# A vision tower with attention and experts: head, left-over groups, expert tile and sums in another order

## The chip, the cores and the metric

The kernel runs on one core of one Trainium2 chip. A core has five engines that run side by side, each through its own list of instructions in order: TensorE (PE, matmuls and transposes), VectorE (DVE), ScalarE (ACT), GpSimd (POOL) and SyncE (SP). They meet through semaphores. Transfers are issued by SP, ACT or POOL and carried by sixteen DMA engines. The metric is the device time of one execution in microseconds (us). The profile is one more execution, taken with the hardware profiler; its times count from the first instruction of the span.

## The reference, cut to what matters

For each of 16 images of 64 channels on 56 x 56 points: a gated 3 x 3 tokenizer, one attention without weights over 3137 tokens, and a mixture of 8 experts whose places run over all images.

```python
t = unfold3x3(x)                                   # [16, 3136, 576]
h1 = relu(t @ W1 + b1)
s = sigmoid(h1 @ W2 + b2)
h = (t * s) @ W3 + b3                              # 64 features a token
h = concatenate([cls_tok, h], axis=1)              # 3137 tokens
n = layernorm(h)
h = h + softmax(n @ n.T / sqrt(64)) @ n
z = layernorm(h).reshape(T, 64)                    # T = 16 * 3137
probs = softmax(z @ gate_w + gate_b)
idx = argmax(probs)                                # one expert a token
pos = place of the token among those of its expert # over all images
kept = pos < ceil(1.25 * T / 8)
y = (relu(z @ w1[idx] + b1[idx]) @ w2[idx] + b2[idx]) * (prob * kept)
out = h + y
```

## The kernel before, in words

One image is worked through in two stages. The *mix* of image b finishes image b - 1 behind its attention (`post`: the context's halves folded, residual, second norm, router, choice, counts) while it makes the tokens of image b (`tok`: convolution, tap logits, gates, products, token sums). The *attention* of image b runs 100 steps of one tile of 128 keys against a quarter of the queries; PE makes the scores of step g (line 697), ACT the exponentials (lines 974 and 977), DVE splits them into a high and a low half (lines 1381 and 1383), and three steps later PE multiplies them with the V tile (line 734). Between the steps lie, for the image before, the places of its tokens (DVE), and four groups of eight expert tiles, one tile every second step: PE's `result` of the tile before (lines 674 and 676) and `hidden` of the tile (line 662), ACT's `hidden_out` (line 953), and nine pieces of finishing on DVE a group. Their steps are fixed by tables (`TURN_STEPS`, `HIDDEN_STEPS`, `FINISH_STEPS`); the order on each engine is the order in which the code is written.

Records of 132 numbers a token go to a table in memory by 25 scatters of POOL an image (line 525), sorted by expert; SP brings them back a group at a time into one of two buffers (`load_pair`, line 429), and POOL writes the finished rows, eight scatters a group (line 537). Each group runs an image or more behind: while image b is in attention, the groups are the second half of the table of image b - 2 and the first half of image b - 1's. So behind the last image three pairs of groups are left: `last_experts(p)` for p = 0, 1, 2. Pair 0 reads records that were reloaded before; pairs 1 and 2 need the last image's scatter.

Within a mix, ACT makes the five gates of a quarter c (line 873), then copies the sums of quarter c - 1 out of PSUM (`sums_out`, line 880); PE's `turn_tokens` (line 620) and its sums of quarter c wait for that copy.

The head, before the first mix: SP issues all 28 loads of weights (line 387), token weights first, then those of gate and experts, all counted by one semaphore. POOL fills the record table (line 463), clears both image buffers, makes constants and then loads image 0 (line 502). DVE clears 17 tiles, waits for all loads and for the constants, packs the token weights by taps (lines 1046 to 1053), splits the expert weights into three bf16 parts (lines 1060 and 1062), packs their biases, and then signals `s_wp`, for which PE and ACT wait before the first mix.

Of the kernel before, what the change touches and what calls it, by code (L numbers as in the profile page):

```python
# [5 lines left out]
P = 128  # L6
ALU = mybir.AluOpType
# [38 lines left out]
def vit_block_kernel(nc, x, cls_tok, W1, b1, W2, b2, W3, b3, gate_w, gate_b, w1, fb1, w2, fb2, out):  # L46
# [3 lines left out]
    D = C  # L50
# [98 lines left out]
    with ExitStack() as ctx:  # L149
# [39 lines left out]


# [102 lines left out]
        w1f = flat[:, 0:TAPS * C].rearrange("p (k o) -> p k o", k=TAPS)  # L293
# [3 lines left out]
        fw1f = flat[:, 1300:1300 + E * FF]  # L297
        fw1r = flat[:, 3400:3400 + E * FF]
        fb2f = flat[0:WP, 5500:5500 + E * D]
        fb2s = flat[0:WP, 6100:6100 + E * D]  # L300
        fb2b = flat[0:WP, 6700:6700 + E * D // 2].bitcast(BF16)
        gwf = flat[:, 7000:7000 + E]
        assert max(3400 + E * FF, LATE + 16 * D) <= FLAT

        s_w = sem("weights_loaded")
        s_cst = sem("constants_made")
        s_wp = sem("weights_packed")
        s_border = sem("borders_zeroed")
# [68 lines left out]
        N_LOADS = 10 + 2 * KT - 1 + 3 + 6  # L377
# [3 lines left out]
        def _(sp):  # L381
            n = [0]
            sp.sem_inc(s_base, FROM)

            def load(dst, src):
                n[0] += 1
                sp.dma_start(dst, src).then_inc(s_w, 16)

            w1v = W1.rearrange("(c k) o -> c k o", k=TAPS)
            w3v = W3.rearrange("(c k) o -> c k o", k=TAPS)  # L390
# [6 lines left out]
            load(b3r[:, :], b3.partition_broadcast(P))  # L397
            load(clsr, cls_tok.rearrange("a b d -> (a b) d"))
            for kt, (ka, kb) in enumerate(PAIRS):
                load(w3p[0:C, kt, :], w3v[:, ka, :])  # L400
                if kb is not None:
                    load(w3p[C:P, kt, :], w3v[:, kb, :])
            for a in range(2):
                load(gwf[D * a:D * a + D, :], gate_w)
            load(gbr[:, :], gate_b.partition_broadcast(P))
            load(fb2f, fb2.rearrange("e d -> (e d)").partition_broadcast(WP))
            for a in range(2):
                load(fw1f[D * a:D * a + D, :].rearrange("p (e f) -> p e f", e=E), w1.rearrange("e d f -> d e f"))
# [1072 lines left out]
```

## Time and profile before

| | |
|---|---|
| median of 3 runs | 4253.75 us (4244.69, 4253.75, 4254.3) |
| the profiled execution | 4242.75 us, span 4241.0 us |
| mean granted clock of TensorE | 0.952 of 2.4 GHz |
| PE busy | 3814.3 us (90%) |
| DVE busy | 3473.6 us (82%) |
| ACT busy | 2879.8 us (68%) |
| POOL busy | 1338.5 us (32%) |
| chain that ended last | PE 54%, DVE 27%, issue 9%, ACT 9% |

Matmuls are pipelined and their ends are modelled, so a busy PE is not PE at its peak, and two matmuls in a row overlap in the rows. The profile names for each group of instructions the idle time of its engine just before it and who ended it. The granted clock is a share of 2.4 GHz and has two levels, so a value between them is a mean over both.

### The profile page before, as it was taken

To read this page: it belongs to the slowest core of one execution; us is meant where nothing else is said; L and a number is where in the kernel's file an instruction comes from. 1 tells how busy PE (TensorE), PEld (TensorE's weight loads), DVE (VectorE), ACT (ScalarE), POOL (GpSimd) and SP (SyncE) were. 2 spreads that over 40 slices of the span, in tenths; PEclk is the share of its full clock that TensorE was granted. 3 is DMA by queue.
4 is the path that set the end of the run, shared out by engine and by line. 5 is a ranking of instruction groups with operands and counts; after the bars stand their busy time and mean duration, and the time that the engine had idled before them with its cause. 6 is when DMAs were issued, how large, how long until landed. Compare 5 with 4: busy or idle time off the path is not lost.

```text
span 4241.0 us, 75944 instructions
## 1 busy us (share of the span) xinstructions
PE 3814.3 (90%) x26016; PEld 2283.6 (54%) x26016; DVE 3473.6 (82%) x5758; ACT 2879.8 (68%) x5917; POOL 1338.5 (32%) x1066
## 2 busy tenths in 40 slices
PE   2898999989899998989989898998989999898975
PEld 1464645546464564646556464655646455464655
DVE  3797979889797988979798797988979798897962
ACT  1776858677585867758677685867768586775842
POOL 1031524314152331514224051422405242241425
PEclk9999999999999999999999999999999999999965
DMA  5200302103030120302003030210302021020001
GB/s 83 31 20 11 58 23 42 42 9 59 16 61 23 31 50 7 65 16 55 20 11 56 8 60 14 48 26 6 57 9 49 20 38 32 4 52 14 19 22 30
DMA packets 175400, 137.80 MB, mean 32 GB/s; under 512 B 78704, under 2 KB 153660, under 8 KB 175033
## 3 DMA queue, kind: packets, MB, share of 16 engines
q0 software_dynamic: 44560, 79.86, 10.7%
q1 hardware_dynamic: 130472, 53.08, 5.2%
q8 instruction: 226, 3.70, 0.4%
q14 instruction: 142, 1.16, 0.1%
HBM read 91.60 MB, written 60.40 MB: 36 GB/s over the span
## 4 chain that ended last, share of the span: by engine, by line
PE 54%; DVE 27%; issue 9%; ACT 9%; SPq 1%; POOL 1%; DMA 0%; DVEq 0%; POOLq 0%; ACTq 0%
PE ps L734 16%; PE ps L697 15%; DVE att L1383 7%; PE ps L576 5%; DVE att L1381 5%; PE ps L590 4%; PE ps L674 3%; PE ps L605 3%; PE ps L662 2%; ACT att L977 2%; PE ps L754 2%; DVE flat L1122 2%; ACT th L873 2%; ACT att L974 1%; DVE st L1087 1%
## 5 line engine op out<-in xcount | busy, mean ns | idle before, releaser
L1383 DVE TENSOR_TENSOR att<-att 128x785 f16<-128x785 f32 x1600 | 1550.2, 977 | 149.6 <-ACT att L977 87.8
L977 ACT ACTIVATE att<-ps 128x785 f32<-128x785 f32 x1600 | 1327.4, 832 | 312.1 <-PE ps L697 261.4
L734 PE MATMUL ps<-att,v 128*128 128x393 f16 (+1 forms) x6400 | 1346.0, 333 | 36.8 <-ACT ctxT L966 17.5
L697 PE MATMUL ps<-kA 128*128 128x393 f16 (+1 forms) x3200 | 1057.4, 330 | 34.8 <-ACT att L977 18.6
L697 PE MATMUL ps<-kB,kA 128*128 128x393 f16 (+1 forms) x3200 | 1057.7, 331 | 0.0
L537 POOL DMA_INDIRECT out_dram<-fo,fidx x560 | 700.3, 1251 | 1058.8 <-DVE fo L1429 788.9
L525 POOL DMA_INDIRECT expert_records<-rec,slot x400 | 478.3, 1196 | 1213.6 <-DVE slot L1293 1096.5
L734 PEld LDWEIGHTS ps<-att,v 128*128 128x128 f16 x6400 | 585.6, 98 | 456.7 <-DVE att L1383 60.3
L1381 DVE CAST att<-att 128x785 f16<-128x785 f32 x1008 | 591.2, 587 | 83.7 <-ACT att L977 47.4
L974 ACT ACTIVATE att<-ps 128x785 f16<-128x785 f32 x592 | 493.4, 834 | 163.0 <-PE ps L697 158.3
L697 PEld LDWEIGHTS ps<-kA 128*128 128x128 f16 x3200 | 312.2, 98 | 308.3 <-ACT att L977 51.5
L873 ACT ACTIVATE th<-ps,b2c 128x784 f32<-128x784 f32 x320 | 286.6, 912 | 276.1 <-PE ps L591 150.4
L697 PEld LDWEIGHTS ps<-kB,kA 128*128 128x128 f16 x3200 | 310.4, 97 | 215.7 <-issue 5.4
L953 ACT ACTIVATE flat<-ps,fbias 128x128 f32<-128x128 f32 x1120 | 349.7, 370 | 39.5 <-PE ps L662 38.3
L674 PEld LDWEIGHTS ps<-fw,flat 128*128 128x128 f32 x2240 | 337.4, 199 | 38.2 <-issue 2.3
L977 ACT ACTIVATION_READ_ACCUMULATOR att<-ps 128x1 f32 x1600 | 331.3, 207 | 0.0
L674 PE MATMUL ps<-fw,flat 128*128 x2240 | 329.0, 271 | 0.8 <-ACT flat L953 0.7
L605 PE MATMUL ps<-flat,w3p 128*64 128x392 f32 x1280 | 318.7, 597 | 10.0 <-ACT flat L880 10.0
L1122 DVE SCALAR_TENSOR_TENSOR flat<-th,xpa 128x784 f32<-128x784 f32 x256 | 243.8, 972 | 101.5 <-ACT th L873 97.0
L590 PE MATMUL ps<-h,w2p 64*128 64x392 f32 x640 | 305.1, 565 | 22.3 <-ACT th L873 22.3
L662 PE MATMUL ps<-flat,fw 128*128 128x128 f16 x3360 | 302.8, 225 | 7.5 <-ACT flat L948 7.2
L591 PE MATMUL ps<-h,w2p 64*128 64x392 f32 x640 | 304.8, 564 | 0.0
(192 smaller groups left out, 3599.8 us busy)
## 6 DMA issues: line engine op xcount, KB each, us to landing
frec<-expert_records SPq DMA_DIRECT2D x70, 528.0 KB, 3.8
xpa<-in_x_dram POOLq DMA_DIRECT2D x32, 784.0 KB
xpb<-in_x_dram POOLq DMA_DIRECT2D x32, 784.0 KB
out_dram<-rec SPq DMA_DIRECT2D x16, 768.0 KB
out_dram<-fo,fidx POOLq DMA_INDIRECT x560
expert_records<-rec,slot POOLq DMA_INDIRECT x400
expert_records<-fillrec POOLq DMA_DIRECT2D x1, 2112.0 KB, 17.2
flat<-in_L_ffn_w_dram SPq DMA_DIRECT2D x2, 512.0 KB
```

Of the source, the lines that this page charges most:

```text
L525: nc.gpsimd.indirect_dma_start(recs, bass.IndirectOffsetOnAxis(slot[:, t:t + 1].bitcast(U32), 0), rec[:, t, :], None, bounds_check=FT * P ...
L537: nc.gpsimd.indirect_dma_start(out_rows, bass.IndirectOffsetOnAxis(fidx[:, r, t:t + 1].bitcast(U32), 0), fo[:, r, D * t:D * t + D], None, ...
L590: nc.tensor.matmul(taps(k)[:, 0:CN], w2p[0:C, kt, :], h1[0:C, c % HB, :], start=True, stop=True)
L605: last = nc.tensor.matmul(bank(SUM_BANK, CN)[D * a:D * a + D], w3p[:, kt, :], prod[:, n % PR, CN * a:CN * a + CN], start=kt == 0, stop=kt ...
L662: last = nc.tensor.matmul(bank(at)[:, P * f:P * f + P], fw1[:, w, bass.ds(expert * FF + P * f, P)], fx[:, r, P * t:P * t + P], start=w == ...
L674: nc.tensor.matmul(dst, fh[:, t % 2, f, :], fw2[:, bass.ds(expert * (NF * D) + D * f, D)], start=f == 0, stop=False)
L697: last = nc.tensor.matmul(dst, kA[:, P * m:P * m + P], keys[:, u * UQ + off:u * UQ + off + n], start=keys is kA, stop=keys is kB)
L734: last = nc.tensor.matmul(dst, v3[:, m, 0:2 * D], part[:, k % HR, off:off + n], start=m == 0 and part is eh, stop=m == NT - 1 and part is el)
L974: nc.scalar.activation(eh[:, g % HR, :], pair(2 * (g % 2)), ACT.Exp, scale=float(D) ** -0.5)
L977: nc.scalar.activation(e32[:, g % ER, :], pair(2 * (g % 2)), ACT.Exp, scale=float(D) ** -0.5, accum_out=rs[:, m, u:u + 1]).then_inc(s_exp, 1)
L1381: nc.vector.tensor_copy(eh[:, g % HR, :], e32[:, g % ER, :]).then_inc(s_eh, 1)
L1383: nc.vector.tensor_tensor(el[:, g % HR, :], e32[:, g % ER, :], eh[:, g % HR, :], ALU.subtract).then_inc(s_el, 1)
```

## The change

Five things are changed.

1. Head, transfers. SP loads the token weights first and packs W1 by its loads (`load_taps`, straight into `w1p`); ACT loads W3 in the same way, b3 and the class token. They count on a semaphore of their own. SP's other loads follow. POOL clears only the borders of the image buffers, makes its constants, issues image 0, and fills the record table behind it.
2. Head, packing. DVE packs the token weights and signals `s_wp`; small clears follow. The expert weights are packed in seven parts between products 3 to 9 of the first mix, behind a wait for the other loads. In the first mix the tap logits and gates of quarter 0 come ahead of the third convolution.
3. Attention: on PE the V products of a step are written ahead of the step's expert tile.
4. Mix: on ACT the copy of the sums of quarter c - 1 comes behind the fourth of five gates, ahead of the last gate, and so ahead of the first two router evacuations in quarter 2.
5. Tail: the two groups of pair 0 move into the last mix. On PE group (0, 0) stands behind the fold and ahead of the router, group (0, 1) behind the counts; on ACT the first behind the squares; on DVE its finishing ahead of the choice, after the table of experts was shifted. In all left-over groups a matmul of 512 columns into an unused bank stands ahead of each tile's result, and the results go to bank 2.

```diff
         @block.sync
+            load_taps(load, w1p, w1v)
             for a in range(2):
-                load(w1f[C * a:C * a + C, :, :], w1v)
-                load(b2f[C * a:C * a + C, :], b2v)
                 load(b1c[C * a:C * a + C, :], b1.rearrange("(c a) -> c a", a=1))
                 load(w2f[C * a:C * a + C, :], W2)
...
             for a in range(2):
-                load(gwf[D * a:D * a + D, :], gate_w)
+                load_later(gwf[D * a:D * a + D, :], gate_w)
...
         @block.gpsimd
-            link(nc.gpsimd.memset(fillrec[:, :], 0.0))
-            link(nc.gpsimd.memset(fillrec[:, COL_ID:COL_ID + 1], float(PAST_END)))
-            pool.dma_start(recs.rearrange("(p r) c -> p r c", p=P),
-                           fillrec[:, :].unsqueeze(1).broadcast_to([P, FT, REC])).then_inc(s_fill, 16)
-
-            for t, v in ((xpa, 0.0), (xpb, 0.0)):
-                link(nc.gpsimd.memset(t[:, :, :], v))
+            for t in (xpa, xpb):
+                for rows, cols in ((slice(0, 1), slice(0, PW)), (slice(H, PH), slice(0, PW)),
+                                   (slice(0, PH), slice(0, 1)), (slice(0, PH), slice(W, PW))):
+                    link(nc.gpsimd.memset(t[:, rows, cols], 0.0))
...
             pool.wait_ge(s_cst, 1)
-            pool.wait_ge(s_border, 1)
+            load_image(0)
+            link(nc.gpsimd.memset(fillrec[:, :], 0.0))
+            link(nc.gpsimd.memset(fillrec[:, COL_ID:COL_ID + 1], float(PAST_END)))
+            pool.dma_start(recs.rearrange("(p r) c -> p r c", p=P),
+                           fillrec[:, :].unsqueeze(1).broadcast_to([P, FT, REC])).then_inc(s_fill, 16)
...
         @block.tensor
+            def last_group(p, r):
+                experts = turn_records(B, p, r)
+                hidden(B, p, r, 0, experts[0], LAST_FH_BANK[0])
+                for t in range(GT):
+                    if t + 1 < GT:
+                        hidden(B, p, r, t + 1, experts[t + 1], LAST_FH_BANK[(t + 1) % 2])
+                    nc.tensor.matmul(bank(BUSY_BANK), kA[:, 0:P], kA[:, 0:512], start=True, stop=True)
+                    result(B, p, r, t, experts[t], LAST_FY_BANK)
...
                     if tok and c == 0:
-                        conv(t, 2)
                         if not post:
                             tap_logits(t, 0)
+                        conv(t, 2)
                     if post and c == 0:
                         fold_context(b)
+                    if post and not tok and c == 0:
+                        last_group(0, 0)
...
+                if not tok:
+                    last_group(0, 1)
...
-            pe.wait_ge(s_cst, 1)
             pe.wait_ge(s_wp, 1)
             mix(-1, False, True)
+            pe.wait_ge(s_we, 1)
...
         @block.scalar
+            load_taps(load, w3p, W3.rearrange("(c k) o -> c k o", k=TAPS))
+            load(b3r[:, :], b3.partition_broadcast(P))
+            load(clsr, cls_tok.rearrange("a b d -> (a b) d"))
...
                         nc.scalar.activation(sqr, cen, ACT.Square).then_inc(s_sq, 1)
+                        if not tok:
+                            last_group(0, 0)
                     if tok and c:
-                        tap_gates(t, c, range(3, KT))
+                        tap_gates(t, c, range(3, 4))
+                        sums_out(t, c - 1)
+                        tap_gates(t, c, range(4, KT))
                     if post and c == 2:
                         router_evacuate(b, 0)
                         router_evacuate(b, 1)
...
-                    if tok and c:
-                        sums_out(t, c - 1)
...
         @block.vector
-            dve.wait_ge(s_w, 16 * N_LOADS)
-            dve.wait_ge(s_cst, 1)
+            dve.wait_ge(s_wt, 16 * TOKEN_LOADS)
...
+            def expert_weights(part):
+                if part == 0:
+                    dve.wait_ge(s_cst, 1)
+                    dve.wait_ge(s_w, 16 * OTHER_LOADS)
...
                 def then(n):
+                    if not post and 3 <= n < 4 + 2 * WP:
+                        expert_weights(n - 3)
...
                     for some in pieces.values():
+                        if residual in some:
+                            placec.at(b)
+                            place_shift(b)
+                        if choose in some:
+                            last_group(0, 0)
```

DVE at the end of the head, before: the packing of the expert weights (`fw`, `fb2p`, `gw`) stands ahead of the signal (the copy to `st`), and the first products (`flat<-th,xpa`) follow it.

```order
L1066 CAST flat<-flat 3x512
L1067 TENSOR_SCALAR flat<-flat,ident 3x512
L1071 TENSOR_TENSOR fb2p<-fb2p,flat 3x512
L1075 MEMSET gw 128x16
L1077 COPY gw<-flat 64x8 x2
L1079 MEMSET flat 64x1
L1080 MEMSET flat 64x63
L1081 COPY st<-b3r 128x1
L1122 SCALAR_TENSOR_TENSOR flat<-th,xpa 128x784 x3
L1122 SCALAR_TENSOR_TENSOR flat<-th,xpb 128x784
L1122 SCALAR_TENSOR_TENSOR flat<-th,xpa 128x784 x4
```

And now, from the last clears on:

```order
L1095 MEMSET rec 128x25x4
L1096 MEMSET ctxT 128x60
L1097 MEMSET segmul 128x8
L1163 SCALAR_TENSOR_TENSOR flat<-th,xpa 128x784 x3
L1163 SCALAR_TENSOR_TENSOR flat<-th,xpb 128x784
L1105 COPY gw<-att 64x8 x2
L1108 CAST fw<-att 128x2048
L1110 TENSOR_TENSOR att<-att,fw 128x2048
L1163 SCALAR_TENSOR_TENSOR flat<-th,xpa 128x784
L1108 CAST fw<-att 128x2048
L1110 TENSOR_TENSOR att<-att,fw 128x2048
L1163 SCALAR_TENSOR_TENSOR flat<-th,xpa 128x784
```

The gate's copies and the first splits now stand between products 3, 4 and 5.

PE in an attention step with an expert tile, before: the last of four score matmuls (`kB,kA`), the result of the tile before (`fw,flat`, `fb2p,ones`), the hidden matmuls (`flat,fw`), then the V products (`att,v`) and the next scores.

```order
L697 MATMUL ps<-kB,kA 128x392
L674 ISA
L674 MATMUL ps<-fw,flat 128x64
L674 ISA
L674 MATMUL ps<-fw,flat 128x64
L676 ISA
L676 MATMUL ps<-fb2p,ones 128x64
L662 ISA
L662 MATMUL ps<-flat,fw 128x128
```

And now:

```order
L712 MATMUL ps<-kB,kA 128x392
L740 MATMUL ps<-att,v 128x393
L740 MATMUL ps<-att,v 128x392
L740 MATMUL ps<-att,v 128x393
L740 MATMUL ps<-att,v 128x392
L689 ISA
L689 MATMUL ps<-fw,flat 128x64
L689 ISA
L689 MATMUL ps<-fw,flat 128x64
L691 ISA
L691 MATMUL ps<-fb2p,ones 128x64
L677 ISA
```

The V products moved from behind the hidden matmuls to the place behind the scores.

PE behind the last attention, before: the fold (`fold,ctxT`), the router (`ident,att` and `gw,att`), the counts (`hot`), and then the first left-over group (`ident,frec`).

```order
L754 MATMUL ps<-fold,ctxT 128x64 x25
L773 MATMUL ps<-ident,att 128x128 x8
L782 MATMUL ps<-gw,att 128x16 x4
L773 MATMUL ps<-ident,att 128x128 x4
L782 MATMUL ps<-gw,att 128x16 x4
L770 MATMUL ps<-ident,att 64x128
L782 MATMUL ps<-gw,att 128x16 x4
L782 MATMUL ps<-gw,att 128x8
L795 MATMUL ps<-hot,tri 128x200
L796 MATMUL ps<-hot,ones 128x200
L650 MATMUL ps<-ident,frec 128x128 x8
L652 TENSOR_LOAD ej
```

And now, directly behind the last V products:

```order
L740 MATMUL ps<-att,v 128x393
L740 MATMUL ps<-att,v 128x392
L769 MATMUL ps<-fold,ctxT 128x64 x25
L665 MATMUL ps<-ident,frec 128x128 x8
L667 TENSOR_LOAD ej
L677 ISA
L677 MATMUL ps<-flat,fw 128x128
```

The whole first group stands between the fold and the router, which follows its last result.

## Rows read from the trace of the kernel before

**Rows 1.** Stretches: length, busy us (instructions) of PE, PEld, DVE, ACT, POOL, clock, DMA.
```profile
1076.00:1329.00 253.00, 234.89 (x1598) 139.06 (x1594) 213.14 (x352) 178.03 (x364) 81.23 (x63) 0.96 0.17 35
...
4120.00:4140.00 20.00, 18.74 (x128) 17.60 (x127) 9.99 (x25) 8.86 (x26) 13.20 (x14) 0.50 0.07 19
...
4160.00:4180.00 20.00, 17.23 (x136) 15.22 (x134) 5.10 (x9) 9.38 (x25) 13.34 (x14) 0.67 0.09 20
```

**Rows 2.** Order of time, head: start, duration, engine, line, operation, count, idle before and releaser.
```profile
1.65 1.85 POOL L463 DMA_DIRECT2D expert_records<-fillrec  x1 [0.32 <-POOL fillrec L462]
...
3.40 3.02 POOL L467 MEMSET xpa<- 128x3364 f32 x1
...
9.53 0.20 POOL L471 MEMSET ident<- 128x128 f32 x1 [0.15 <-POOL xpb L467]
...
15.30 3.04 POOL L502 DMA_DIRECT2D xpa<-in_x_dram  x2 [0.31 <-POOL ident L493]
...
25.64 22.00 SPq L387 DMA_DIRECT2D fb1c<-in_L_ffn_b_dram  x2
...
50.14 0.11 DVE L1044 MEMSET w3p<- 64x64 f32 x1 [35.99 <-DMA fb1c<-in_L_ffn_b_dram]
...
72.95 4.19 PE L576 MATMUL ps<-xpa,w1p 128*64 128x392 f32 x12 [72.95 <-DVE st L1081]
```

**Rows 3.** Transfers of the page: issuer, size of one, us to landing.
```profile
expert_records<-fillrec POOLq DMA_DIRECT2D x1, 2112.0 KB, 17.2
```

**Rows 4.** Queues from 20 to 40 us: packets, MB, share of sixteen engines.
```profile
q0 software_dynamic: 716, 2.80, 88.1%
q1 hardware_dynamic: 671, 0.39, 16.6%
```

**Rows 5.** POOL's queue from 42 to 44 us.
```profile
q0 software_dynamic: 2, 0.00, 0.1%
```

**Rows 6.** Order of time, DVE: expert packing, and products of the first mix.
```profile
57.23 1.23 DVE L1060 CAST fw<-flat 128x2048 bf16<-128x2048 f32 x1
...
94.70 0.97 DVE L1122 SCALAR_TENSOR_TENSOR flat<-th,xpb 128x784 f32<-128x784 f32 x1
...
101.72 0.97 DVE L1122 SCALAR_TENSOR_TENSOR flat<-th,xpa 128x784 f32<-128x784 f32 x1 [0.69 <-ACT th L873]
```

**Rows 7.** Order of time, PE and DVE in the last quarter of a mix.
```profile
1128.14 0.60 PE L620 MATMUL ps<-ident,flat 64*128 64x64 f32 x6 [4.03 <-ACT flat L880]
...
1131.87 0.69 DVE L1160 TENSOR_TENSOR v<-att,v 128x512 f16<-128x512 f32 x1 [0.23 <-ACT v L888]
```

**Rows 8.** Who waited for the context copy (line 966): us, times.
```profile
  PE ps L734: 17.5, 32
```

**Rows 9.** Order of time, an attention step with an expert tile.
```profile
1183.52 0.98 DVE L1383 TENSOR_TENSOR att<-att 128x785 f16<-128x785 f32 x1
...
1184.06 0.55 PE L674 MATMUL ps<-fw,flat 128*128 x4
...
1184.81 0.83 PE L734 MATMUL ps<-att,v 128*128 128x393 f16 x4
```

**Rows 10.** Order of time, tail: ACT, PE and POOL, each in its own order.
```profile
4092.94 1.54 ACT L926 ACTIVATE att<-att 128x1600 f32<-128x1600 f32 x1 [17.34 <-DVE att L1089]
...
4100.96 1.09 PE L773 MATMUL ps<-ident,att 128*128 128x128 f32 x4 [14.38 <-DVE att L1112]
...
4118.88 1.80 PE L662 MATMUL ps<-flat,fw 128*128 128x128 f16 x12 [1.19 <-ACT flat L948]
...
4131.87 0.26 PE L676 MATMUL ps<-fb2p,ones 128*128 x1
...
4168.73 0.97 POOL L537 DMA_INDIRECT out_dram<-fo,fidx  x1 [2.13 <-DMA out_dram<-fo,fidx]
...
4181.19 0.97 POOL L537 DMA_INDIRECT out_dram<-fo,fidx  x1 [2.07 <-DMA out_dram<-fo,fidx]
...
4222.96 0.97 POOL L537 DMA_INDIRECT out_dram<-fo,fidx  x1 [4.04 <-issue]
```

More of the change, by code:

```diff
@@ L395, in _ @@
                 load(b1c[C * a:C * a + C, :], b1.rearrange("(c a) -> c a", a=1))
                 load(w2f[C * a:C * a + C, :], W2)
[L397 to L402, printed above, removed]
+                load(b2f[C * a:C * a + C, :], b2v)
@@ L413, in _ @@
-            assert n[0] == N_LOADS, n
+                    load_later(fb1c[:, :, f], fb1[:, P * f:P * f + P].rearrange("e p -> p e"))
+            assert n == [SYNC_LOADS, OTHER_LOADS], n
             def write_rows(b):
@@ L612, in turn_tokens @@
                 pe.wait_ge(s_sum, t * NCP + (c + 1))
+                if not c:
+                    pe.wait_ge(s_cst, 1)
                 settle(pe)
@@ L665, in hidden, with result @@
                 last.then_inc(f_m, 1)
-            def result(i, p, r, t, expert):
+            def result(i, p, r, t, expert, at=FY_BANK):
                 pe.wait_ge(f_ma, i * FT + p * HT + (r * GT + t + 1))
@@ L847, in _ @@
             mix(B - 1, True, False)
-            for p in range(0, 3):
-                last_experts(p)
+            for p in range(1, 3):
+                for r in range(2):
+                    last_group(p, r)
         @block.scalar
@@ L938, in mix @@
                         router_evacuate(b, 3)
+                if not tok:
+                    last_group(0, 1)
                 if tok:
@@ L1014, in _ @@
             mix(B - 1, True, False)
-            for p in range(0, 3):
-                last_experts(p)
+            for p in range(1, 3):
+                for r in range(2):
+                    last_group(p, r)
         @block.vector
@@ L1429, in finish_group, with last_group @@
                     nc.vector.tensor_tensor(fo3, fo3, frec[:, r, :, D:2 * D], ALU.add).then_inc(f_o, 1)
-            def last_experts(p):
-                expc.at(B * 2 + p)
-                for r in range(2):
-                    for part in range(FINISH):
-                        finish_group(B, p, r, part)
-                expc.ends()
+            def last_group(p, r):
+                if r == 0:
+                    expc.at(B * 2 + p)
+                for part in range(FINISH):
+                    finish_group(B, p, r, part)
+                if r == 1:
+                    expc.ends()
             def next_oldest(i):
@@ L1453, in _ @@
             mix(B - 1, True, False)
-            place_all(B - 1)
+            place_last(B - 1)
             for p in range(0, 3):
-                last_experts(p)
+                for r in range(2):
+                    if p or r:
+                        last_group(p, r)
 _INS = ['x', 'cls_tok', 'L0_tok_W1', 'L0_tok_b1', 'L0_tok_W2', 'L0_tok_b2', 'L0_tok_W3', 'L0_tok_b3',
```

197 lines of the change are left out of this document (103 added, 94 removed).

## The prediction

> **What bounds the kernel now.** I read the page first, then the stretches by image, the head in order of time, the queues of the head, and the tail engine by engine. An image in the middle has PE busy for 235 of 253 us at a granted clock of 0.96, DVE for 213; two stretches of the tail have 0.50 and 0.67 [rows 1]. The middle is a dense pipeline, (4086.6 - 72.95) / 16 = 251 us an image from PE's start to the end of the last fold [rows 2, 10], and the two places where engines stand still are the head and the tail. The head first: PE's first matmul starts at 72.95 and was released by the last packing instruction on DVE; DVE began to pack at 50.14 after 35.99 us idle, released by the landing of fb1c, the last of SP's loads, whose issue alone held SP from 25.64 for 22.00 us [rows 2]. So the head is a chain of three: all loads, then all packing, then PE. POOL's image load was issued from 15.30, behind the record fill (1.65) and two whole-tile memsets (3.40 to 9.53) [rows 2]. In the tail the chain is PE's fold, DVE's norm, PE's router from 4100.96, DVE's choice, POOL's scatter of the records, their reload and four expert groups, with POOL's writes behind them, the last eight from 4222.96 [rows 10].
>
> **The change part by part.** *Head, image.* Ahead of the image's issue at 15.30 stand at least 1.75 us of fill (1.65 to 3.40) and 6.1 us of whole memsets (3.40 to 9.53); both go, and eight border memsets come, at most 0.26 us each by the ident memset that takes 9.53 to 9.79 [rows 2], so 1.6 to 2.1 us. Issue moves to 15.30 - 1.75 - 6.1 + 1.8 = 9.2 or a little before. How long the transfer takes: the fill landed 17.2 us after its issue, at 18.9 [rows 3]; the image, behind it in the same queue, was over at about 42, since from 42 to 44 that queue moved 2 packets [rows 5]. That is 23 us for 3.2 MB. From 20 to 40 the queue moved 2.80 MB at 88% of the sixteen engines, packet for packet with SP's queue (716 against 671) [rows 4]; without any competitor 3.2 MB would take 3.2 / 2.80 * 20 * 0.881 = 20 us. In the new order no fill stands ahead, but SP's expert loads start some 6 us earlier and compete for longer. I take 24 us from the first descriptors at about 10: the image lands at 34. Bounds: 30 (no competitor) and 42 (where it lands now).
>
> *Head, weights.* SP has issued 26 loads by 25.64 [rows 2], 1.0 us each, so its ten token loads take 10 us and ACT's six run beside them; they land while the image is on its way. Packing ahead of PE is 9 instructions where it was 72.95 - 50.14 = 22.8 us, and lies beside the image too. PE then waits for the image alone and starts at 34 instead of 72.95: -39 us, bounds -43 and -31. A stall goes, and the image is late next. The fill, now behind the image, lands later than all else, so at about the 50 us of now; SP waits for it before its first record reload, needed only after the first attention has started, so it is hidden. Were the image there at 20, packing would be the bound.
>
> Here a page's rule speaks against the change. The trace shows the engines full from 20 to 40, 88 + 17% [rows 4]. The Trainium skill (DMA: Bandwidth & Descriptors, "Issuing engines are not separate DMA queues") says that DMAs issued from different engines interleave on the same sixteen, so that a second issuer saves issue time only. By that rule the loads together end no sooner than the 50 us of now; the trace agrees, as its engines have no room left. It would cost the gain only if PE waited for them all, which is a rival below.
>
> *Head, expert weights.* The expert packing, 57.23 to the end at 72.95, so 15.7 us on DVE [rows 2, 6], moves between products 3 to 9 of the first token stage, behind a wait for SP's other loads. Product 3 starts 94.70 - 72.95 = 21.8 us after PE does, so at about 56 in the new time; by then the other loads (50 now, same bytes) should be in, at 50 to 56. What is queued behind the wait on DVE is product 4, for it the gates on ACT, for those PE. DVE idles 0.69 us before a product of this stage, which takes 0.97 [rows 6]; seven such gaps give back 4.8 of 15.7 us. PE uses a product five places after its gate, and five places are 5 * 1.66 = 8.3 us: that hides most of the rest, 15.7 - 4.8 - 8.3 = 2.6. I take +2, bounds 0 and +10. Tap logits ahead of the third convolution: 0 within 1 us. Head in sum: -39 + 2 = -37.
>
> *Sums copied ahead of the last gate.* In the mix shown, one of fifteen between images, PE idles 4.03 us before 1128.14 for that copy [rows 7]. It will start some 3 us earlier. But the next PE work with a reader, the transposes of the keys, also waits for DVE's low parts, at 1131.87 and 0.69 long, so until 1132.56 [rows 7], 0.5 us before they run today; and DVE goes on into the attention without a gap. So at most 0.5 us of 3 comes through. In the third quarter the copy now stands ahead of two router evacuations, which costs as much. I take 0 in all, bounds -0.5 and +0.5 us an image, so 15 * 0.5 = 8 us either way.
>
> *Expert tile behind the V products.* The number of instructions is the same. At an expert step PE now runs the tile at 1184.06 and V at 1184.81, and the low part that V needs ended at 1183.52 + 0.98 = 1184.50 [rows 9]: V first would have stood 0.44 us before the tile could start. DVE is the bound there, so later waits shrink by as much. Two of three context copies an image already make PE wait, 17.5 us in 32 times [rows 8]; the copy is queued on ACT behind the evacuation of the hidden tile, which comes later by one V (0.67), and one of the three loses its cover of a result and a turn. I take +0.25 us an image from this, +4 in all, bounds -4 and +20 (three waits of 0.4).
>
> *Tail.* The first left-over group moves ahead of the router on PE, and on ACT behind the squares at 4092.94, 1.54 long. The router's first transpose starts at 4100.96 after 14.38 us idle [rows 10], so there is a gap, but ACT fills it only from 4094.5: the copy of the turned records, for which PE waits 1.19 us today, then the group, which now takes from 4118.88 to 4132.1, 13.25 us [rows 10], at half clock (0.50 from 4120 to 4140 [rows 1]). Eight matmuls of 512 columns are added, 0.43 us each at 1.2 GHz, 0.21 at 2.4. So the group ends at 4112.3 if the clock stays at half, at about 4106 if it is full after the first tiles; the router is late by 5 to 11 us. I take 4109.5: +8.5. The finishing on DVE lies beside the router's steps. What the move frees is nothing by itself: the left-over groups today lie beside the record scatter, and POOL's order is unchanged, so their 16 writes still follow that scatter. Behind it POOL needs eight writes and a drain a group, 4168.73 to 4181.19, 12.46 us. From 4181.19 three more put the last eight at 4218.6 against 4222.96 today [rows 10]: faster expert groups can give 4.4 us, no more. If the clock stays at half, the added matmuls cost 4 * 8 * 0.43 = 13.8 us there, and some 4 more if the third of that stretch that now has the full clock (0.67 [rows 1]) loses it. I take 0, bounds -4 and +18. Tail: +8, bounds 0 and +29.
>
> The sum: -37 + 0 + 4 + 8 = -25. The profiled execution took 4242.75 (span 4241.0 and 1.75 around it), so 4217.75. The three runs have a median of 4253.75 and a lowest of 4244.69; the mean of all four is 4248.9, 6 above the profile. I put the forecast on that: 4248.9 - 25 = 4224, own range 4212 to 4238.
>
> **The rivals.** *Cover in the head fails* (PE waits for the bus). The image, held up by SP's packets, lands at 42, and the expert loads come so late that DVE stalls 10 us in the first products. For it: packet for packet sharing [rows 4]; against: the shared packets of SP are small, 17% of time for as many packets. Head -31 + 10 = -21, so 4240. By the page's rule alone, with PE waiting for all loads to 50, the head would give -23 and the time would be 4238.
>
> *Half clock throughout the tail.* The added matmuls lengthen six groups. For it: the first group at 0.50 throughout; against: the 0.67 later on, where a part of the groups ran at full clock [rows 1]. Tail +25 to +29: 4243. The Trainium skill (TensorE: Matmul & The Clock Gate, Part 1) says that the throttled clock is the default and that activity releases it. By it, the added matmuls would release it sooner, and the tail be 0: 4216; the first group's 13.25 us of gapless work at half clock do not bear it out.
>
> *The V products stand in front of a late DVE* (slower). In each expert step PE waits for the low part with the tile behind it, 36 steps an image; the scores, the exponentials and so DVE start later, and the wait doesn't shrink. Price: 0.44 us at the step shown, if half of the steps do so 0.44 * 18 = 8 us an image, 127 in all; I price it at half that, 4 us an image, 4 * 16 = 64: 4224 - 4 + 64 = 4284. For it: DVE and PE are both near full; against: DVE holds up to two steps of work in its ring, so PE's wait doesn't starve it. It decides from 25 / 16 = 1.6 us an image.
>
> *More than forecast.* The clock holds through the mixes, as the copy no longer stops PE for 4 us, and in the tail groups: -8 and -8 on top: 4208.
>
> *The change does less than it says*: expert packing waits until the first mix is over and PE for it; in the order it stands between products, so I give it no more than a part of the first rival.
>
> **How the numbers follow.** Forecast 0.47; cover fails 0.14; half clock 0.14; more than forecast 0.16; V in front of DVE 0.09. A measurement of this kernel tells 0.3%, 13 us, from no change. Faster by more (under 4236): nearly all of the forecast 0.45, more than forecast 0.16, a third of the two middle rivals 0.10, sum 0.71. Within: the rest of those, and the mild half of the slower one, 0.21. Slower: 0.08. Range: 4202 (head -43, tail 0, clock held) to 4250 (half clock and a late image together); this leaves out the slower rival and a little of the best case.
>
> **What would show it.** Right: PE's first matmul at 32 to 36, released by the image; record fill landing after it; DVE idle under 3 us before the first expert cast; the first fold some 37 us earlier; images still 251 us apart in the mean; the router's first transpose 5 to 11 us further from the fold's end than now; the last write about 66 us after POOL's first write behind the scatter. Wrong: PE starting after 42; images more than 1.5 us longer; waits of V for DVE in the expert steps that sum to more than 2 us an image; last groups over 16 us each.

## The result, and the profile after

The changed kernel takes 4237.72 us (median of seven, 4235.04 to 4241.27) where the kernel before, timed beside it, takes 4251.56 (4240.71 to 4254.3): a ratio of 0.9973, interval 0.9963 to 0.9983. The forecast was 4224 and a gain of 25 us; the gain is 14 by the medians. The profiled executions are 4236.56 and 4242.75 us, 6.2 us apart; since every step below is read from rows, it is these 6.2 us that the steps have to explain.

| | before | after |
|---|---|---|
| span of the profiled execution | 4241.0 | 4234.8 us |
| mean granted clock | 0.952 | 0.958 |
| PE / DVE busy | 3814.3 / 3473.6 | 3804.9 / 3471.1 us |
| PE's first matmul | 72.95 | 37.06 us |
| V step 10 of image 0 | 164.10 | 127.11 us |
| first fold | 326.76 | 290.95 us |
| images apart, mean of 14 | 250.3 | 252.4 us |
| V step 10 to V step 99, mean of 15 | 159.24 | 160.50 us |
| fold to V step 10, mean of 15 | 86.91 | 87.63 us |
| last fold | 4075.66 | 4069.54 us |
| last fold to the end of the span | 165.35 | 165.27 us |

V step k is the start of the V products of key step k (of 100) in an attention, by the rows of those matmuls; fold to V step 10 therefore holds a mix and the first steps of the attention behind it. The table says where the time went: the head gave 37.0 us, the sixteen attentions took back 20.3 of it (15 times 1.26 and 1.4 in the last), the fifteen mixes 10.8 (0.72 each), and the tail is as long as it was. These are the steps between two profiles. In the nine profiles of the runs below that share the head's transfers, V step 10 of image 0 lies between 125.4 and 130.7 us, so the 37.0 hold for these two profiles and are known to some 4 us.

The head of the changed kernel in order of time (start, duration, engine, line, operation, count, idle before and its releaser), to be read beside [rows 2, 6]:

```profile
8.67 3.22 POOL L480 DMA_DIRECT2D xpa<-in_x_dram  x2 [0.32 <-POOL ident L516]
...
19.82 0.07 DVE L1097 MEMSET segmul<- 128x8 f32 x1
...
37.06 3.60 PE L589 MATMUL ps<-xpa,w1p 128*64 128x392 f32 x12 [37.06 <-DMA xpb<-in_x_dram]
...
37.29 1.71 POOL L521 DMA_DIRECT2D expert_records<-fillrec  x1 [22.07 <-issue]
...
49.46 2.84 DVE L1163 SCALAR_TENSOR_TENSOR flat<-th,xpa 128x784 f32<-128x784 f32 x3 [29.57 <-ACT th L903]
...
53.49 1.23 DVE L1108 CAST fw<-att 128x2048 bf16<-128x2048 f32 x1
```

PE is released by the image; DVE has been done since 19.82, and the expert weights are there when DVE comes to them. The two folds of both kernels that frame the middle, before and then after:

```profile
326.76 5.79 PE L754 MATMUL ps<-fold,ctxT 128*128 128x64 f32 x50
...
4075.66 10.93 PE L754 MATMUL ps<-fold,ctxT 128*128 128x64 f32 x50 [0.90 <-ACT ctxT L966]
```

```profile
290.95 5.80 PE L769 MATMUL ps<-fold,ctxT 128*128 128x64 f32 x50
...
4069.54 10.93 PE L769 MATMUL ps<-fold,ctxT 128*128 128x64 f32 x50 [0.90 <-ACT ctxT L1000]
```

35.8 us ahead at the first, 6.1 at the last. Who waited for the copy of the context in the changed kernel (us, times), the line that answers to [rows 8], where it was 17.5 in 32:

```profile
  PE ps L740: 31.8, 48
```

And one of those waits, at V step 25: PE and ACT in an attention. Before, the copy of V's sum (line 966) followed the V products at once:

```profile
1188.65 0.83 PE L734 MATMUL ps<-att,v 128*128 128x393 f16 x4
...
1189.52 0.82 ACT L966 COPY ctxT<-ps 128x785 f32<-128x785 f32 x1
...
1190.39 0.84 PE L734 MATMUL ps<-att,v 128*128 128x393 f16 x4 [0.24 <-ACT ctxT L966]
```

And now, V step 24 and the step behind it:

```profile
1157.05 0.83 PE L740 MATMUL ps<-att,v 128*128 128x393 f16 x4
...
1157.72 0.55 PE L689 MATMUL ps<-fw,flat 128*128 x4
...
1158.68 0.62 ACT L987 ACTIVATE flat<-ps,fbias 128x128 f32<-128x128 f32 x2 [0.51 <-PE ps L677]
...
1159.19 0.81 ACT L1000 COPY ctxT<-ps 128x785 f32<-128x785 f32 x1
...
1160.06 0.84 PE L740 MATMUL ps<-att,v 128*128 128x393 f16 x4 [0.76 <-ACT ctxT L1000]
```

The V products that end the quarter are done at 1157.9, but ACT's copy of their sum stands behind the evacuation of the hidden tile, and that tile now comes behind V: the evacuation waits 0.51 us for it, the copy runs from 1159.19 and PE stands for 0.76 us. By step, the mean waits of an image for the copy went from 0.24, 0 and 0.85 (V steps 25, 50, 75) to 0.76, 0.38 and 0.85, and those for DVE's low part from 0.06 to 0.82 at step 44.

### The profile page after: what moved, and what is told of

Same layout as the page of the kernel before. It is cut to its first block, busy times and chain, and to the rows that moved or that the text cites. A ratio compares the mean times of both kernels' runs of the same rounds, so it can differ in the third digit from the quotient of the medians.

```text
span 4234.8 us, 76027 instructions
## 1 busy us (share of the span) xinstructions
PE 3804.9 (90%) x26064; PEld 2277.8 (54%) x26064; DVE 3471.1 (82%) x5739; ACT 2912.1 (69%) x5917; POOL 1320.9 (31%) x1072
## 4 chain that ended last, share of the span: by engine, by line
PE 56%; DVE 25%; ACT 9%; issue 8%; POOL 1%; DMA 1%; DVEq 0%; POOLq 0%; ACTq 0%
PE ps L740 17%; PE ps L712 15%; DVE att L1431 6%; PE ps L589 5%; DVE att L1429 4%; PE ps L603 4%; PE ps L689 4%; PE ps L677 3%; ACT att L1011 2%; DVE flat L1163 2%; PE ps L769 2%; PE ps L618 2%; ACT th L903 2%; ACT att L1008 2%; PE ps L797 2%
## 5 line engine op out<-in xcount | busy, mean ns | idle before, releaser
L551 POOL DMA_INDIRECT out_dram<-fo,fidx x560 | 679.4, 1213 | 1093.6 <-DVE fo L1477 841.3
L740 PEld LDWEIGHTS ps<-att,v 128*128 128x128 f16 x6400 | 601.8, 98 | 578.0 <-DVE att L1431 92.8
L618 PE MATMUL ps<-flat,w3p 128*64 128x392 f32 x1280 | 305.7, 563 | 59.5 <-DVE flat L1163 59.1
L603 PE MATMUL ps<-h,w2p 64*128 64x392 f32 x640 | 309.0, 572 | 22.4 <-ACT th L903 22.2
L689 PE MATMUL ps<-fw,flat 128*128 x2240 | 313.7, 263 | 0.0
L604 PE MATMUL ps<-h,w2p 64*128 64x392 f32 x640 | 309.7, 573 | 0.0
L677 PE MATMUL ps<-flat,fw 128*128 128x128 f16 x3360 | 290.3, 222 | 14.1 <-ACT flat L982 14.1
## 6 DMA issues: line engine op xcount, KB each, us to landing
expert_records<-fillrec POOLq DMA_DIRECT2D x1, 2112.0 KB, 15.4
```

The lines of the kernel that those rows point to most:

```text
L551: nc.gpsimd.indirect_dma_start(out_rows, bass.IndirectOffsetOnAxis(fidx[:, r, t:t + 1].bitcast(U32), 0), fo[:, r, D * t:D * t + D], None, ...
L603: nc.tensor.matmul(taps(k)[:, 0:CN], w2p[0:C, kt, :], h1[0:C, c % HB, :], start=True, stop=True)
L618: last = nc.tensor.matmul(bank(SUM_BANK, CN)[D * a:D * a + D], w3p[:, kt, :], prod[:, n % PR, CN * a:CN * a + CN], start=kt == 0, stop=kt ...
L677: last = nc.tensor.matmul(bank(at)[:, P * f:P * f + P], fw1[:, w, bass.ds(expert * FF + P * f, P)], fx[:, r, P * t:P * t + P], start=w == ...
L689: nc.tensor.matmul(dst, fh[:, t % 2, f, :], fw2[:, bass.ds(expert * (NF * D) + D * f, D)], start=f == 0, stop=False)
L740: last = nc.tensor.matmul(dst, v3[:, m, 0:2 * D], part[:, k % HR, off:off + n], start=m == 0 and part is eh, stop=m == NT - 1 and part is el)
```

## The experiments

All times are medians. The kernel before was timed beside each group: 4248.36 beside the first four, 4247.85 beside the second, 4248.37 beside the last two.

**Tile ahead of V again.** PE's block of the expert tile goes back ahead of the early convolution and the V products.

```diff
+                    for q in range(4):
+                        if g - RLAG in HIDDEN_STEPS[q]:
...
+                            hidden(b, q // 2, q % 2, t, experts[t])
                     if more and g in EARLY_CONV:
...
                         last.then_inc(s_pv, 1)
-                    for q in range(4):
-                        if g - RLAG in HIDDEN_STEPS[q]:
...
-                            hidden(b, q // 2, q % 2, t, experts[t])
```

> The changed kernel with one part undone: on PE the expert tile stands again ahead of the step's V products. Theory A (the V products in front cost 1.3 us an image): PE's idle time in an attention falls from 4.27 us to about 2.65, the stretch from V step 10 to V step 99 from 160.5 to 159.2, PE waits for 32 context copies instead of 48, and the time is 16 x 1.26 = 20 us below the changed kernel, near 4217. Rival B (the images are longer because of the earlier copy of the sums in the mix, and what is seen in the attention is only its echo): the attention stays at 160.5, the image at 252.4, the time at 4237.

Measured: 4214.34 us (4207.66 to 4222.58), ratio 0.9925 [0.9911, 0.9939]. The attention (V step 10 to V step 99) is 159.28, the idle time of PE in it 2.67 us, where the changed kernel has 4.23. The wait at step 44 fell from 0.82 to 0.07. What V waited for, of this run:

```profile
  DVE att L1431: 85.8, 174
  ACT ctxT L1000: 47.6, 64
```

and of the changed kernel (us, times, matmuls and weight loads together):

```profile
  DVE att L1431: 126.2, 229
  ACT ctxT L1000: 82.3, 96
```

Theory A holds, and more than it said came back, 23 us: the fold to V step 10 fell too, from 87.63 to 87.04.

**Sums behind the last gate again.** On ACT the gates and the copy return to their order of before.

```diff
-                        tap_gates(t, c, range(3, 4))
-                        sums_out(t, c - 1)
-                        tap_gates(t, c, range(4, KT))
+                        tap_gates(t, c, range(3, KT))
...
+                    if tok and c:
+                        sums_out(t, c - 1)
```

> The changed kernel with another part undone: on ACT the copy of the sums comes again behind the last gate and behind two router evacuations in quarter 2. Theory A2 (the earlier copy costs 0.7 us an image from the fold to V step 10, since it delays the router, 2.15 us of waiting at its second transposes): that stretch falls from 87.6 to 86.9, 15 x 0.7 = 10 us, time near 4227. Rival B2 (this stretch is longer for the V products in front, too): it stays at 87.6 and the time at 4237. Rival B of the first run: all of the 2.1 us an image come back, time near 4206.

Measured: 4239.64 (4237.82 to 4243.8), the stretch from the fold to V step 10 is 87.78. Theory A2 falls: the earlier copy costs nothing. B2 is what the row says, 2 us off its time.

**Both undone.** The two edits above together.

> The changed kernel with both parts undone, so that the head and the tail alone are left of the change. If the two costs add: images 250.3 us apart as before, time 4237 - 20 - 10 = 4207. If they share one cause, the time is that of the better of the two runs before it. If neither is the cause (rival: the new head puts the images in another phase against the clock of PE, whose half-clock stretches then fall on dearer work): images stay at 252.4 and the time at 4237.

Measured: 4209.55 (4207.41 to 4210.81), ratio 0.9908 [0.9893, 0.9923]; images 250.45 apart, attention 159.24, fold to V step 10 86.93, as in the kernel before. Head and tail alone give 38.8 us. So the whole loss hangs on the V products, although a third of it shows in the mix (10.8 of 31.1 us), where nothing but the sums was moved.

**Group (0, 0) behind the router.** From the run before.

```diff
-                    if post and not tok and c == 0:
-                        last_group(0, 0)
...
                 if not tok:
+                    last_group(0, 0)
                     last_group(0, 1)
```

(the same on ACT and DVE)

> As the run before, and group (0,0) is moved behind the router and the counts, ahead of group (0,1), on PE, ACT and DVE; the added matmuls stay. Theory (in the tail the group ahead of the router costs 4.1 us at POOL's record scatter, and the added matmuls give 4.4 back because the last groups run at 0.8 to 0.9 of the clock instead of 0.67): the scatter starts 47 us behind the fold instead of 51.3, the span ends 161 us behind the last fold instead of 165.3, so 4 us below the run before. Rival (it is the group ahead of the router that keeps the clock up, and without it the last groups fall back to 0.67): the tail stays at 165 us and the time is the same.

Measured: 4205.15 (4202.49 to 4206.09); the scatter starts 46.75 us behind the last fold where it was 51.25, and the span ends 159.91 behind it where it was 165.11. The clock of the last groups stays up (0.83, below), so the theory holds: the group ahead of the router is a cost of 4 to 5 us. The other profiles agree: in the seven with the group ahead of the router the scatter starts 50.7 to 51.4 us behind the last fold, in the four with it behind, at 46.7.

**Copy covered.** From the run before: V first at steps 27, 52 and 77 only, and on ACT

```diff
+                    if m == LAG - 1 and u:
+                        context_out(u - 1)
                     for q in range(4):
...
-                    if m == LAG - 1 and u:
-                        context_out(u - 1)
```

> From the run with the late group (4205): at the three steps 27, 52 and 77 of an attention, whose V products end a quarter, the V products stand ahead of the expert tile, and on ACT the copy of the context stands ahead of that step's evacuation of the hidden tile; at all other steps the tile stays in front. Theory (PE waits for the copy because it starts 0.5 to 0.9 us later than the V products allow, and a tile between V and the next V would cover it): the two waits of 1.09 us an image (0.24 and 0.85) fall under 0.2, the stretch from V step 10 to 99 from 159.2 to near 158.2, time 4205 - 16 = 4189. Rival (DVE, 12 us idle of 159, is the bound next): DVE's low parts make PE wait instead and the attention stays above 159.0.

Measured: 4192.47 (4189.57 to 4197.86), ratio 0.9873 [0.9856, 0.989]. Who waited for the copy now, matmuls alone:

```profile
  PE ps L751: 5.4, 16
```

The waits for the copy fell from 17.5 us to 5.4 (0.33 at step 75 is left), but the attention only from 159.27 to 158.71: at step 31 the wait for DVE's low part grew from 0.16 to 0.38. The theory has the cause and came out short: 12.7 us came, not 16. The rival names what took the rest, though the attention did not stay above its 159.0.

**Copy ahead, V first everywhere.** The ACT edit above alone, in the changed kernel.

> The changed kernel, V products in front everywhere, with one edit: on ACT the copy of the context stands ahead of the step's evacuation of the hidden tile. Theory (the V products in front cost mostly by the copy, which ACT does behind an evacuation that now comes one V later): the waits at V steps 25 and 75, 0.76 and 0.85 us, fall under 0.25 each, that at 50 (0.38) stays, the attention goes from 160.5 to about 159.3 and the time from 4238 to about 4219. Rival (the low parts of DVE, 0.82 us at V step 44 and 0.46 at 62, are the cost and the copies lie beside them): the attention stays above 160.2, the time above 4233.

Measured: 4224.42 (4222.79 to 4226.69). The waits at 25 and 75 fell to nearly nothing and 0.34, the attention to 159.97, 0.5 of the 1.3 us. All waits for the copy together fell from 1.98 to 0.71 us an attention, less than the 1.09 of the kernel before, but those for DVE's low parts rose from 1.48 to 1.90, where the kernel before has 0.74. So a part of what the copy no longer holds, the low parts hold; what is left of the cost lies with them (0.83 at step 44, 0.47 at 62, where the 0.57 of step 63 went). Neither the theory nor its rival has the whole.

**Scores made twice.** From the run with both undone: PE makes the scores of steps 60 and 61 twice, which lengthens the attention and touches no order.

```diff
+                        again = halves(2 * (g % 2)) if g in (60, 61) else []
-                        for dst, off, n in halves(2 * (g % 2)):
+                        for dst, off, n in [*again, *halves(2 * (g % 2))]:
```

> From the run that has neither the V products in front nor the earlier copy (4209.6): the score matmuls of steps 60 and 61 are made twice, 8 more of 0.167 us, 1.33 us of PE an image, and nothing else moves. It stretches the attention as the V products in front do, without moving them. Theory P (the 0.7 us an image that the stretch from the fold to V step 10 lost is a matter of when the image comes round against PE's half-clock stretches): attention 160.5, that stretch near 87.6 in nearly every image instead of 85.5 to 88.6, images 252.4 apart, time 4209.6 + 21 + 10 = 4241. Rival O (the order of V and tile in the first steps costs it): that stretch keeps its mean of 86.9, time 4231.

Measured: 4233.23 (4232.63 to 4236.92). The attention grew by 0.52 us, since a wait of 0.57 us for DVE at V step 63 went; the fold to V step 10 grew from 86.93 to 87.95, with 88.6 in ten of fifteen images. 16 times 0.52 and 15 times 1.02 are 23.6, and the runs are 23.7 apart. The mix got dearer without any edit in it. What differs between its images is the clock: the same stretch of two mixes of this run, 30 to 43 us behind the folds at 544.51 and 1045.81 (length, busy us of PE, PEld, DVE, ACT, POOL, clock, DMA):

```profile
574.50:587.50 13.00, 11.52 (x66) 6.18 (x67) 6.21 (x16) 6.70 (x10) 3.21 (x1) 0.87 0.01 1
...
1075.80:1088.80 13.00, 11.71 (x53) 6.62 (x53) 4.15 (x11) 5.78 (x9) 3.21 (x1) 0.61 0.01 2
```

The first image reaches V step 10 after 85.6 us, the second after 88.6. The run with both undone has the same pair, 0.87 and 0.61 for images of 85.5 and 88.5, but only five of its fifteen are the dear ones. Theory P holds in kind, not in size: the time is nearer to the rival's 4231, as the attention grew by 0.52 and not by 1.3, but the stretch did not keep its 86.9.

The changed kernel shows the same without an edit. Over those 13 us behind the fold its clock is 0.61 or less in thirteen of fifteen images, where the kernel before has 0.61 in four, 0.74 in six and 0.87 in five. And from the fold to the first V product, ahead of all the products that were moved, it takes 68.26 us instead of 67.62: 0.63 of the 0.72 us lie there, which leaves the rival, the order of the first steps, 0.09. So how long a mix takes goes with where its half-clock stretches fall, and that changes with the length of the images. That the clock sets the length is argued from the instructions being the same; no run sets it alone. The mixes of runs with the same code differ by 0.3 us in the mean (86.93 to 87.21), so the 0.72 is known no better than that.

**No added matmuls.** From the run with the late group, without the matmul of 512 columns ahead of each result.

```diff
-                    nc.tensor.matmul(bank(BUSY_BANK), kA[:, 0:P], kA[:, 0:512], start=True, stop=True)
```

> From the run with the late group (4205): the added matmuls of 512 columns in the left-over groups are left out, so the tail has the order of the kernel before with the results in another bank. Theory (the added matmuls hold the clock up and give the last groups 4 to 5 us): the clock from the reload to the end falls back to about 0.67, the last groups go from 12.1 to 12.9 us to 13.2 to 13.9, the span ends 165 us behind the last fold instead of 159.9, time 4210. Rival (the clock of these groups follows from when the tail begins): the tail stays at 160 and the time at 4205.

Measured: 4213.9 (4208.19 to 4217.02), and the span ends 168.30 us behind the last fold, 8.4 later. PE from the reload to the last write, with the added matmuls (the run before them) and without:

```profile
4122.00:4185.00 63.00, 45.88 (x416) 39.51 (x416) 19.70 (x36) 26.11 (x72) 40.16 (x41) 0.83 0.17 43
```

```profile
4117.00:4190.00 73.00, 54.14 (x384) 50.35 (x384) 19.63 (x36) 26.26 (x72) 40.85 (x43) 0.55 0.14 37
```

32 matmuls more, and PE is busy for 8 us less. The theory holds, and by more than it said (168.30, not 165, and 0.55, not 0.67). The rival, that the clock follows from when the tail begins, falls: from POOL's first write behind the scatter to its first write of the last group, the clock is 0.80 to 0.84 in all ten profiles with the added matmuls, whose last folds lie between 4029 and 4074, and 0.66 and 0.55 in the two without, at 4076 and 4038. Without them, POOL's first write of the last group waits for DVE:

```profile
4188.31 0.97 POOL L551 DMA_INDIRECT out_dram<-fo,fidx  x1 [5.37 <-DVE fo L1472]
```

**Convolution first in the head.** In the first mix the third convolution stands again ahead of the tap logits.

```diff
-                        if not post:
-                            tap_logits(t, 0)
                         conv(t, 2)
+                        if not post:
+                            tap_logits(t, 0)
```

(the same on ACT)

> The changed kernel with one part of its head undone: in the first mix the third convolution stands again ahead of the tap logits and the gates of quarter 0. Theory (the 15.7 us of expert packing cost nothing because the logits ahead of the convolution let DVE's first product start 12.4 us behind PE's first matmul instead of 19.0): the first product starts 6 us later, the packing no longer fits, and V step 10 of image 0 comes 4 to 6 us later behind PE's first matmul than 90.05. Rival (the packing fits anyway, between the products' waits for the gates): V step 10 stays within 1.5 us of 90.05 behind PE's first matmul.

Measured, in a single run: 4240.22. The first product starts 16.96 us behind PE's first matmul instead of 12.40, and V step 10 of image 0 92.43 instead of 90.05: 2.4 us, between the two. But the other nine runs, whose heads are the changed kernel's, have the first product at 12.35 to 15.26 and V step 10 at 88.53 to 92.54, so 2.4 us do not stand out. The first V product does, a little: 73.73 here, 69.92 to 72.83 there. The later start is shown; what the order of the logits is worth is not.

**Sums ahead with the copy covered.** The changed order of the sums in the fastest kernel.

> From the run with the copy covered (4192.5): the sums are copied ahead of the last gate, as in the changed kernel. Theory (this edit moves waits of the mix about and is worth nothing, as the pairs of runs with and without it, 4239.6 to 4237.7 and 4209.6 to 4214.3, have it on either side): within 6 us of 4192.5, the stretch from the fold to V step 10 within 0.4 of 86.9. Rival (it gains: the copy no longer holds PE for 3.75 us an image): that stretch at 86.2 or less, time 4182.

Measured: 4191.2 (4187.56 to 4193.76), ratio 0.9872 [0.9855, 0.989], against 4192.47 without it; the stretch is 86.72. No difference that these runs can tell. These two kernels beat both the changed kernel, by 45 to 47 us, and the kernel before, by 55 to 57.

## Why the prediction was wrong, point by point

- **Head, image and weights: right in the mechanism, 3 us off.** Image issue 8.67 (said: 9.2 or a little before), PE released by the image, fill behind it without a reader that waits. The transfer took 28.4 us from its issue and not 24 from its first descriptors, so PE started at 37.06 and not at 34: -35.9 instead of -39, inside the bounds. The fill, last of the loads, landed 15.4 us behind its issue at 37.29, at 52.7, no sooner than the 50 of before, and PE did not wait for it. The Trainium skill (DMA: Bandwidth & Descriptors, "Issuing engines are not separate DMA queues") has transfers of all issuers run on the same engines, so that a second issuer saves issue time only. The trace agrees by that landing. The fill's line of the profile's page:

```profile
expert_records<-fillrec POOLq DMA_DIRECT2D x1, 2112.0 KB, 15.4
```

- **Head, expert packing: hidden, its size not known.** +2 was said; from PE's first matmul to V step 10 of image 0 it was 91.15 and is 90.05, so -1.1 between the two profiles. By the spread of the runs with the same head (88.53 to 92.54) anything from -2.6 to +1.4 is possible against the one profile of before, and the tap logits ahead of the convolution, priced at 0 within 1 us, have no price from the one run on them. That the head comes to -37.0 where -37 was said is two misses that cancel, 3 us each.
- **Sums copied ahead: right in the size, in the mechanism in part.** 0 was said; with the earlier copy the pairs of runs differ by -1.9, +4.8 and -1.3 us, within the 8 us either way that were allowed. Of the wait of 4.03 us [rows 7] 0.89 is left, and this stands in its place:

```profile
1076.48 0.63 PE L788 MATMUL ps<-ident,att 128*128 128x128 f32 x4 [2.15 <-ACT att L934]
...
1094.98 0.56 PE L635 MATMUL ps<-ident,flat 64*128 64x64 f32 x6 [0.89 <-ACT flat L910]
...
1101.66 1.57 PE L618 MATMUL ps<-flat,w3p 128*64 128x392 f32 x4 [2.82 <-DVE flat L1163]
```

  The router waits for its evacuation, which now stands behind the copy, as the working said. The sums at the end of the mix wait for DVE's products, which the working did not have; it named DVE's low parts, for which PE waits about as long as before (2.54 and now 2.33 us). In the mean of fifteen mixes PE's wait for the copy ahead of its transposes fell from 3.77 to 0.89 us, at the router it rose from 0.77 to 2.15 and at the products from none to 3.79.
- **Expert tile behind the V products: the step that failed.** +0.25 us an image and +4 in all were said; it costs 1.26 us in each attention (20.3 in all) and, through the length of the image, 0.72 in each mix (10.8). The mechanism was named: the copy queued behind the evacuation of a later tile, one of the three copies losing its cover. The size came from that one cover alone, with the gain on DVE's side set against it. PE's idle time in an attention rose by 1.6 us: 0.9 at the copies (0.52 at step 25, 0.38 at 50) and 0.7 at DVE's low parts, where the working had the waits shrink: at step 44 the tile had covered a late low part, and with the tile in front again that wait is nearly gone. The attentions alone reach the bound of +20. That a longer image also makes the mix dearer was in no term. The sign that the prediction named for this, images more than 1.5 us longer, came: 2.1.
- **The slower rival, V in front of a late DVE,** had one half of this mechanism, at 4 us an image: it had V wait for low parts in half of the 36 expert steps, and they cost 0.7 us at few steps. It was to decide from 1.6; measured is 31.1 / 16 = 1.9 with the mix, and the kernel is faster all the same, because the tail took nothing of the head's 37.0 where the rival's sum had it take 8.
- **Tail: two terms missed, and by luck they cancelled to 0 instead of +8.** The router comes 20.2 us behind the fold's end (4080.5) instead of 14.38 [rows 10], so 5.8 later, in the 5 to 11; of that 4.2 reach the scatter, as it follows the router's start after 20.2 us, where it was 21.9 (4122.84 behind 4100.96). Router and scatter now:

```profile
4100.68 0.64 PE L788 MATMUL ps<-ident,att 128*128 128x128 f32 x4
...
4120.88 0.98 POOL L539 DMA_INDIRECT expert_records<-rec,slot  x1 [12.65 <-DVE slot L1334]
```

  What the prediction put at 0 between -4 and +18, the left-over groups behind the scatter, is a gain of 4.6 against the kernel before. Against the run without the added matmuls it is 8.4, but the tail of that run is 3 us longer than that of the kernel before, at a lower clock. The clock of the groups now, against 0.67 before [rows 1]:

```profile
4160.00:4180.00 20.00, 18.43 (x165) 16.11 (x165) 5.09 (x9) 9.83 (x29) 12.53 (x13) 0.83 0.06 12
```

  And POOL's first writes behind the scatter and of the last group, 61.7 us apart where 66.3 were before and "about 66" was said:

```profile
4155.08 0.97 POOL L551 DMA_INDIRECT out_dram<-fo,fidx  x1 [2.16 <-issue]
...
4216.79 0.97 POOL L551 DMA_INDIRECT out_dram<-fo,fidx  x1 [2.47 <-DVE fo L1477]
```

  4.6 us, what the floor of POOL's writes (4.4) let through. The added matmuls raise the clock, and the argument against that, one group of 13.25 us at half clock, was taken from groups that lacked the very matmuls in question. The Trainium skill (TensorE: Matmul & The Clock Gate, Part 1) has the throttled clock as the default and activity as what releases it. The trace agrees with 0.83 against 0.55.

In sum, between the profiles: -37.0 in the head, +20.3 in the attentions, +10.8 in the mixes, -0.1 in the tail, -6.0 of the 6.2 measured; the other 0.2 lie between the last V products and the last fold. The medians are 14 apart because the runs of the kernel before lie between 4240.71 and 4254.3 and its profile was near the lower end.

## What to carry to other kernels

Where an engine waits for a copy that stands in another engine's queue, the order of two blocks on the first decides what the copy stands behind on the second: move the block and the copy together, or not at all (moving both at three steps of a hundred gave 12.7 us, moving the block everywhere lost 23). Before a reorder is priced by one place, list the waits it touches by step, and ask for each what covers it now. In a stretch that is bound by short steps on a half-clocked TensorE, more work can be less time (8.4 us less here, for 32 matmuls more).

## What was not expected of the hardware

The same mix takes 85.5, 86.5, 87.8 or 88.6 us to V step 10, with the same instructions, and its half-clock stretches do not fall alike (0.61 against 0.87 over the same 13 us). An edit far from the mix that lengthens the image by 0.5 us put ten of fifteen images on the dearest of these, and so cost 23.6 us instead of the 8.3 of the attentions alone. It may also be why a kernel's runs differ: in the run with the tile ahead of V, whose profiled images fall mostly on 86.4 and 87.7, the five executions go from 4207.66 to 4222.58 as their mean clock goes from 0.958 to 0.954. Only the fastest of them was traced, so this is not shown. And POOL stood for 22.07 us ahead of the fill's issue, until 0.2 us behind PE's release by the image, and SP for 26.99 with the issue of two loads of 4 KB each; what held them no run shows:

```profile
11.65 26.99 SPq L407 DMA_DIRECT2D fb1c<-in_L_ffn_b_dram  x2
```
